# Transposes of the identity into an unread PSUM bank, in the beginning of a two-layer kernel

## The edit

TensorE's first wait is for two increments of GpSimd's constants (the identity) and no longer for twelve; the wait for all twelve stands in the first `cols` step. A new step, `spare`, stands at ten places of HEAD. Only TensorE acts on it: it transposes the identity into bank 2, which nothing reads, 16, 4, 9, 13, 15, 10, 7, 5, 25 and 10 times, 114 in all. No other engine's work changes.

```diff
+SPARE = (16, 4, 9, 13, 15, 10, 7, 5, 25, 10)
...
-    te.wait_ge(s["const_pool"], N_POOL_CONST)
+    te.wait_ge(s["const_pool"], 2)
     for step, b, n in k.order:
         f, lap = k.first[state_of(b)], lap_of(b)
         if step == "cols":
+            te.wait_ge(s["const_pool"], N_POOL_CONST)
...
+        elif step == "spare":
+            for _ in range(SPARE[n]):
+                te.transpose(banks[2][:, 0:P], c_.ident[:, :], c_.ident[:, :])
```

More of the change, by code:

```diff
@@ L52 @@
 HEAD = """
[L53 to L72, removed]
@@ L73 @@
-    0attend:4 0sw:6 0sw:7 0proj:3.3 0turn:5 0turn_vu:3 0look:3.0 0sc:6 0sc:7 2fin0:0 0su:8 0attend:5 0o_out:1
+    0stats:0 0silu:0 1stats:0 0wqkv_load:0 0mod_load:0 0x0:0 0norm:0 1norm:0 0spare:0 0cols:0 0setup:0 1x0:0 0mod_load:1
+    0w0_load:0 0spare:1 0cols:1 0feat:0 0rows:0 1feat:0 0kq:0 1mod_load:0 0kq:1 1mod_load:1 0v:0 0bias0:0 0setup0:0
+    0ga0_load:0 1silu:0 0sc0:0 0sc0:1 0wt0:0 0wt0:1 1kq:0 1ga0_load:0 1kq:1 0tp0:0 0sc0:2 0sc0:3 0wt0:2 0wt0:3 0tp0:1
+    0v:1 1sc0:0 1cols:0 0w1_load:0 1sc0:1 1wt0:0 0tp0:2 0tp0:3 0sc0:4 0pv0:0 0sc0:5 1sc0:2 1tp0:0 0wt0:4 0pv0:1 0wt0:5
@@ new lines @@
+    1v:0 1wt0:1 0sc0:6 0tp0:4 0sc0:7 0tp0:5 0wt0:6 0wt0:7 1v:1 1tp0:1 1sc0:3 1wt0:2 0pv0:2 1wt0:3 0tp0:6 0tp0:7 1sc0:4
+    1sc0:5 1tp0:2 1tp0:3 1pv0:0 1wt0:4 1wt0:5 0pv0:3 1sc0:6 1sc0:7 1wt0:6 1tp0:4 1pv0:1 1wt0:7 1tp0:5 0out0:0 0out0:1
+    0stats:1 1tp0:6 1tp0:7 1bias0:0 1pv0:2 0norm:1 1cols:1 1pv0:3 0spare:2 0feat:1 1out0:0 0cn1:0 1out0:1 0gc:0 0cn2:0
+    0twist:0 0gc:1 1stats:1 0cn3:0 1norm:1 0gc:2 0cn4:0 1feat:1 0spare:3 1gc:0 0cn1:1 0spare:4 0cn2:1 0spare:5 0cn3:1
+    0spare:6 0cn4:1 0cn1:2 1cn1:0 1rows:0 0cn2:2 1gc:1 0cn3:2 1gc:2 0cn4:2 1cn2:0 0gate0:0 1twist:0 0fin0:0 0stats:2
@@ new lines @@
+    1cn3:0 0norm:2 0spare:7 1cn4:0 2x0:0 2stats:0 0spare:8 0feat:2 0spare:9 0proj:0.0 1cn1:1 0proj:0.1 0vc:0 1cn2:1
+    2norm:0 0vc:1 1cn3:1 2ga0_load:0 0look:0.0 0look:0.1 1cn4:1 0vc:2 2feat:0 1cn1:2 0proj:0.2 2bias0:0 2kq:0 0tables:0
+    2kq:1 1cn2:2 0turn_vu:0 0proj:0.3 2sc0:0 2sc0:1 2wt0:0 2v:0 2wt0:1 1cn3:2 0look:0.2 0term:0 0proj:1.3 2tp0:0 2tp0:1
+    2sc0:2 2sc0:3 2wt0:2 2v:1 2wt0:3 1cn4:2 2sc0:4 1gate0:0 0proj:1.0 0proj:0.4 2sc0:5 2tp0:2 2wt0:4 2tp0:3 2wt0:5
+    0proj:1.2 0proj:1.1 2pv0:0 0w:0.0 0w:0.1 2pv0:1 2tp0:4 2sc0:6 2sc0:7 2wt0:6 2tp0:5 2wt0:7 0turn_vu:1 0su:0 0su:1
@@ new lines @@
+    0sw:0 0sw:1 2pv0:2 0look:1.0 0sc:0 0vc:3 2tp0:6 2tp0:7 1fin0:0 0su:2 0sw:2 0weigh:0 0look:1.1 0look:1.2 0term:1
+    0w:1.0 2pv0:3 0sc:1 0sc:2 0turn:0 2out0:0 2out0:1 0proj:1.4 0weigh:1 0su:3 2stats:1 2norm:1 0su:4 0proj:2.2
+    0attend:0 0sw:3 0sw:4 2feat:1 0proj:2.3 0sc:3 0turn:1 0weigh:2 2cn1:0 1stats:2 1norm:2 2twist:0 2cn2:0 2gc:0
+    0attend:1 2gc:1 0w:1.1 2cn3:0 0turn:2 2gc:2 2cn4:0 0proj:2.1 0proj:2.0 0turn_vu:2 2cn1:1 0attend:2 0look:2.0
+    0look:2.1 2cn2:1 0o_out:0 0weigh:3 0su:5 2cn3:1 0sw:5 0look:2.2 0term:2 0sc:4 0sc:5 0turn:3 0w:2.0 2cn4:1 0weigh:4
@@ L74 @@
+    2cn1:2 0proj:3.1 0weigh:5 0proj:3.2 0proj:3.0 0proj:2.4 2cn2:2 0w:2.1 0attend:3 2cn3:2 0turn:4 2cn4:2 0su:6 0su:7
+    2gate0:0 0attend:4 0sw:6 0sw:7 0proj:3.3 0turn:5 0turn_vu:3 0look:3.0 0sc:6 0sc:7 2fin0:0 0su:8 0attend:5 0o_out:1
     0weigh:6 2stats:2 0sw:8 0look:3.1 0term:3 0proj:3.4 0turn:6 0look:3.2 0weigh:7 0sc:8 0w:3.0 0w:3.1 0attend:6
-    0weigh:8 0su:9 2norm:2 0sw:9 0turn:7 0su:10 0sw:10 0sc:9 0attend:7 0turn:8 0sc:10 0su:11 0attend:8 0o_out:2
-    0weigh:9 0weigh:10 0sw:11 1feat:2 0turn:9 2feat:2 0sc:11 0attend:9 0turn:10
+    0weigh:8 0su:9 2norm:2 0sw:9 0turn:7 0su:10 0sw:10 0sc:9 0attend:7 0turn:8 0sc:10 0su:11 0attend:8 0o_out:2 0weigh:9
@@ L77 @@
+    0weigh:10 0sw:11 1feat:2 0turn:9 2feat:2 0sc:11 0attend:9 0turn:10
 """
```

## What the kernel has to compute

```python
mod = (_silu(L0_c) @ L0_wmod).reshape(8, 6, 1, -1)      # the same again for layer 1
h = _layernorm(x) * (1 + ca) + sa
x = x + ga * _L0_attn_ref(h, W_qkv, b_qkv, W_out, b_out)   # 16 heads, blocks of 64 tokens
h = _layernorm(x) * (1 + cb) + sb
x = x + gb * _L0_ffn_ref(h, ...)     # global net (gc), 3 cycles of a 4-layer net (cn1..cn4) and a twist
h = _layernorm(x) * (1 + ca1) + sa1
x = x + ga1 * _L1_attn_ref(h, ...)   # 8 heads, causal, with a look-ahead term
h = _layernorm(x) * (1 + cb1) + sb1
x = x + gb1 * _L1_ffn_ref(h, ...)    # 8 experts, each takes its top 128 tokens
```

## Baseline

| | before |
|---|---|
| device time, median of 3 runs | 1940.7 us (1939.27 to 1941.66) |
| the profiled execution's own time | 1941.66 us |
| its span in the profile | 1941.7 us |
| TensorE matmuls (PE) busy | 1911.9 us, 98% |
| TensorE weight loads (PEld) busy | 1317.8 us, 68% |
| VectorE / ScalarE / GpSimd busy | 56% / 47% / 36% |
| share of PE in the chain that ended last | 96% |

### Profiler output for the unedited kernel

One profiled execution on the slowest core, in us unless ns is written; L12 is line 12 of the kernel. 1 busy time (PEld: TensorE's weight loads), 2 busy tenths in 40 slices (PEclk: granted clock), 3 DMA queues, 4 the chain that ended last, 5 costly groups with the idle time before them and its releaser, 6 DMA issues.

```text
span 1941.7 us, 30308 instructions
## 1 busy us (share of the span) xinstructions
PE 1911.9 (98%) x11192; PEld 1317.8 (68%) x11192; DVE 1093.9 (56%) x2904; ACT 919.0 (47%) x1970; POOL 694.8 (36%) x769
## 2 busy tenths in 40 slices
PE   8989999999999999999999999999999999999998
PEld 5835655765575666557656655665786888888887
DVE  5767676558556746656585655577534447223221
ACT  5646666556565555655665566454334321111111
POOL 3302334334332433252343324343443433333332
PEclk9989999999999999999999999999999999999999
DMA  3020001000000100010001000050130223333333
GB/s 129 2 87 15 12 1 39 1 23 12 28 23 1 39 1 23 1 39 15 9 13 28 13 10 15 23 176 2 31 85 4 59 73 98 66 76 79 85 76 70
DMA packets 59696, 76.78 MB, mean 40 GB/s; under 512 B 7120, under 2 KB 52824, under 8 KB 59296
## 3 DMA queue, kind: packets, MB, share of 16 engines
q1 hardware_dynamic: 46448, 57.28, 8.9%
q0 software_dynamic: 12288, 16.79, 5.0%
q10 hardware_dynamic: 816, 0.79, 0.1%
HBM read 53.71 MB, written 21.00 MB: 38 GB/s over the span
## 4 chain that ended last, share of the span: by engine, by line
PE 96%; DVE 2%; ACT 1%; DMA 0%; issue 0%; POOL 0%; SPq 0%; ACTq 0%; DVEq 0%; POOLq 0%
PE bank L765 15%; PE bank L982 12%; PE bank L995 11%; PE bank L832 7%; PE bank L887 4%; PE bank L856 4%; PE bank L868 4%; PE bank L781 3%; PE bank L750 3%; PE bank L591 3%; PE bank L900 3%; PE bank L617 3%; PE bank L841 3%; PE bank L712 2%; PE bank L818 2%; PE bank L692 2%
## 5 line engine op out<-in xcount | busy, mean ns | idle before, releaser
L1232 ACT ACTIVATE h<-bank 128x512 f32<-128x512 f32 x128 | 76.3, 597 | 363.9 <-PE bank L982 352.8
L982 PE MATMUL bank<-xin,ew 128*128 128x256 f32 x1024 | 234.3, 381 | 0.0
L995 PE MATMUL bank<-ew,h 128*128 128x256 f32 x1024 | 226.7, 379 | 0.0
L1776 POOL TENSOR_TENSOR s<-s,ri 128x256 f32<-128x256 f32 (+3 forms) x128 | 160.0, 1268 | 156.5 <-DVE ri L1531 156.5
L995 PEld LDWEIGHTS bank<-ew,h 128*128 128x128 f32 x1024 | 194.2, 190 | 27.7 <-issue 1.5
L982 PEld LDWEIGHTS bank<-xin,ew 128*128 128x128 f32 x1024 | 189.5, 190 | 23.4 <-issue 0.2
L1814 POOL DMA_INDIRECT out<-y,indices x64 | 104.2, 1628 | 265.9 <-DVE y L1668 164.9
L1208 ACT ACTIVATE s<-s,mn 128x128 f32<-128x128 f32 (+3 forms) x256 | 141.0, 552 | 109.0 <-DVE mn L1524 108.9
L1509 DVE SCALAR_TENSOR_TENSOR th<-th,bank 128x384 f32<-128x384 f32 (+1 forms) x192 | 104.3, 594 | 112.0 <-ACT th L1199 110.6
L1668 DVE SCALAR_TENSOR_TENSOR y<-bank,gates,gbe 128x256 f32<-128x256 f32 x64 | 31.0, 484 | 238.5 <-PE bank L995 230.1
L832 PE MATMUL bank<-look,term 128*128 128x384 f32 (+3 forms) x512 | 152.7, 438 | 0.0
(11 more groups left out here) (320 smaller groups left out, 3641.3 us busy)
## 6 DMA issues: line engine op xcount, KB each, us to landing
ew<-L_ffn_w SPq DMA_DIRECT2D x24, 1024.0 KB
x1s<-x_scratch SPq DMA_DIRECT2D x8, 512.0 KB
out<-x1s SPq DMA_DIRECT2D x8, 512.0 KB, 2.9
xn_scratch<-n_xn SPq DMA_DIRECT2D x8, 512.0 KB, 2.9
x<-L_attn_x SPq DMA_DIRECT2D x7, 512.0 KB, 3.8
x_scratch<-x SPq DMA_DIRECT2D x7, 512.0 KB, 3.0
wqkv<-w_qkv SPq DMA_DIRECT2D x1, 3072.0 KB, 10.7
wqkv<-L_wmod SPq DMA_DIRECT2D x2, 1024.0 KB, 8.0
```

The costliest lines, as they stand in the source:

```text
L982: mm = te.matmul(banks[i][:, g * 2 * P:(g + 1) * 2 * P], w1[:, kk, (2 * n + g) * P:(2 * n + g + 1) * P], xin[:, kk, :, :].rearrange("p h s ...
L995: mm = te.matmul(banks[i][:, 0:D], ex.h1[:, g, n * P:(n + 1) * P], w2[:, g, :], start=(g == 0), stop=(g == FC - 1))
L1776: done = g.tensor_tensor(sc, sc, b1.ri[u % 2][:, m, :].unsqueeze(2).to_broadcast([P, 2, w]), ALU.mult)
```

## Timing with the edit

The kernel needs nearly the same time, 0.31% less.

| | before | after |
|---|---|---|
| device time, median | 1940.82 us (10 runs, 1938.91 to 1943.35) | 1935.82 us (10 runs, 1933.5 to 1936.14) |
| the profiled execution's own time | see below | 1935.96 us |
| its span | 1941.7 us | 1934.6 us |

The ratio of the times is 0.9969, with a 95% interval of 0.9961 to 0.9977. The kernel is faster by 5.0 us by the medians, 0.26%. The two spans lie 7.1 us apart.

The account below looks back on a forecast made before the run. The prediction took TensorE to bound the kernel (98% busy, 96% of the chain): 12 us saved at the higher clock, 2 paid for transposes, rest near 10 us, giving 1930.5 us, range 1923 to 1939.

Parts of the forecast that it names:

- The beginning: Start of the kernel, no drop recorded: 48 eight-column products take 10.5 us, 5 us more than later ones; 2 us counted.
- TensorE bounds the kernel: Whole kernel: TensorE is 98% busy and 96% of the chain of waits, so the saving is carried to the end.
- The second stretch: Near 111 to 125 us: TensorE's chain runs at its lower clock, down to 1.2 GHz; 5 us at stake.
- the third: Near 142 to 152 us: TensorE's chain runs at its lower clock, down to 1.2 GHz; 4 us at stake.
- 2 us for fillers: Price of the added transposes: about 13 us of them against some 10 us of waits they fill; about 2 us lost.
- its cost of about 13 us: The 98 transposes behind the first two spare steps, at 0.14 us each, cost about 13 us.
- The first stretch: Near 87 to 94 us: TensorE's chain runs at its lower clock, down to 1.2 GHz; 1.2 us at stake.
- Nothing is lost behind: After the added transposes, to the kernel's end: the rest near 10 us is carried on, since TensorE stays the bound.

## Looking back

### Why the prediction was mostly right, and where it missed

The main cause of the measured outcome is TensorE's clock: the added transposes of the identity, which nothing reads (the fillers), kept it at 2.4 GHz in two stretches in which TensorE waits for other engines. The kernel before ran at a granted clock of 0.50 around the first layer's feed-forward part (111 to 125 us) and ahead of the second layer's first projection (142 to 152 us), the changed one at 1.00. The eight products of 512 columns at the end of each stretch took 5.91 and 6.17 us before (in a trace at the median time) and 3.70 and 3.67 us after. With products of 8 columns as fillers, as long at the full clock and at the same places, the kernel took 1945.49 us against 1935.82 us, and the clock fell in both stretches again. The Trainium skill, page "TensorE: Matmul & The Clock Gate", section "Part 1: The HAM clock gate", says that the throttled state is the default and that activity releases it. The beginning agrees with the first: until about 20 us an eight-column product takes 0.22 us, at the full clock 0.11. As to the second, with twice as many fillers of 8 columns TensorE was busy for 10.00 of 10 us at a clock of 0.51, so being busy did not by itself release the clock here, and the measurement decides.

Point by point (how far the work is ahead is the difference of the starts of the same matmul in two traces; that of the kernel before is one at its median time):

- *TensorE bounds the kernel, so what its chain saves is carried on.* Right for the bound (97% of the chain after). From 145 to 1115 us the changed kernel stays 6.9 us ahead.
- *The second stretch, 111 to 125 us, is worth 5 us and the third, 142 to 152 us, 4, less 2 us for fillers.* The mechanism was right. Measured net, they brought 4.5 us and 2.8 us, 7.3 us in all where the forecast had 7. With the third stretch's fillers alone the work was 2.9 us ahead behind it. With the second's alone the lead went from -1.0 us at the start of the stretch to 3.4 us at its end, and to 4.5 us behind the third, which had become shorter. In the count of fillers behind the first two groups the prediction has 98 where there are 94; its cost of about 13 us for them stays.
- *The first stretch, 87 to 94 us, is worth 1.2 us.* This step failed. Its 9 fillers stand behind the second layer's 32 eight-column products (4.75 us), and the clock was down before they began: they took 2.18 us, 0.24 each, and the first of the eight transposes behind them began at 90.62 us, 2.4 us later than in the kernel before (88.23). The rest of these transposes (1.42 us for all eight against 1.97 for seven) and the output projection (1.89 us against 2.53) won most of it back. Net, beginning and first stretch together were 0.3 us behind at 109 us. What these nine fillers do by themselves is open, as no run leaves them out alone. From those 32 products to the first product of 512 columns behind them (the feed-forward part's) the changed kernel takes 11.54 us and the kernel before 11.04; but with the two groups of fillers at the start left out it takes 9.95 us, where the other trace of the kernel before, which comes there as late, takes 11.57.
- *The beginning is worth 2 us.* This failed too. The 16 fillers took 3.68 us at 0.23 each, a wait of 3.97 us followed them, and the 48 eight-column products behind them still took 3.55 and 6.87 us (3.55 and 6.96 before). With the 16 and 4 fillers of the start left out and the first wait as before the kernel took 1936.29 us, the same. The clock record shows 1.00 for this stretch; what shows the low clock is a matmul's length, 0.22 us where later ones take 0.11.
- *Nothing is lost behind.* This failed by 1.6 us. A stretch at 1.2 GHz of 3.4 us appears near 1119 us, a thousand microseconds behind the last filler, where both traces of the kernel before have 1.00. It stands in all six traces of kernels with fillers, at the same work each time. Timeline of TensorE in the kernel after, and then the same groups in the kernel before:

```profile
1116.18 1.93 PE L930 MATMUL bank<-wgate,hT1t 128*128 128x8 f32 x16
1117.96 2.10 PE L839 MATMUL bank<-look,term 128*128 128x384 f32 x4
1119.99 1.98 PE L894 MATMUL bank<-pT,vc 128*64 128x128 f32 x16
```

```profile
1124.90 1.54 PE L832 MATMUL bank<-look,term 128*128 128x384 f32 x4
1126.37 1.09 PE L887 MATMUL bank<-pT,vc 128*64 128x128 f32 x16
```

  The clock falls close behind 16 eight-column products, in the first of the two groups. That the shifted work meets the clock's control at another moment fits this, but why it fell in six of six and in neither trace without fillers was not isolated.

The sum was 10 us and the medians give 5.0. Of the 5 us missing, 3.5 lie in the beginning and the first stretch (3.2 forecast, -0.3 measured) and 1.6 near 1119 us. The range of 1923 to 1939 us held the time, and the direction was right; the two stretches that paid came within 0.3 us of their forecast, while the other two gains, 1.2 and 2 us, together came to nothing. Part of the optimism lay in the trace itself: it showed an execution of the kernel before whose work behind 152 us was 1.9 us behind that of a second one.

### What to carry to other kernels

When a tuned kernel is bound by TensorE, look for groups that cost twice what the same shape costs elsewhere and for waits of TensorE in and before them (0.6 to 3 us here). Transposes of 128 columns that nothing reads, as long as the wait, can be worth the lost speed: 7.3 us here, for some 4.6 us of waits filled in each of two stretches. Products of 8 columns in their place made the kernel slower (1945.49 us). Fillers placed behind a row of eight-column products ran at half speed, since the clock was down already, and whether they gain or cost is open here; try the kernel with and without them. Before sizing a gain of a few microseconds, take a second trace of the unchanged kernel, and look for falls of the clock in the whole span after the change, not only where it acts.

### What the runs showed of the hardware

- A busy TensorE can stand at the low clock: in the kernel with twice as many fillers of 8 columns it was busy 10.00 of 10 us at a clock of 0.51. With half of these, as long at the full clock as the transposes and at their places, the clock was 0.50 from 115 to 120 us, where the transposes kept 1.00.
- The moments at which the clock changes differ between executions of one program. Two traces of the kernel before differ by 1.9 us behind 152 us, and its times spread from 1938.9 to 1943.5 us. The same page of the Trainium skill, in the same section, says that the point of the transition varies from run to run with where the first matmul falls. The two traces agree that it varies: in one the clock fell behind the second layer's 32 eight-column products (3.74 us), in the other within them (4.17 us).
- Low stretches can absorb earlier differences. Two kernels that differed by 1.55 us at 82 us were level at 94 us: the one that came first had a low stretch of 6.8 us and took 4.75 us for its 32 eight-column products, the other one of 3.4 us and took 3.74 us.
- The clock differs more between executions of the changed kernel than their times do. The mean granted clock of its ten executions is 0.993 to 0.998, their times lie within 2.6 us, and one of them was traced (0.996). Where the clock was low in the other nine is not known.
